# Projection that starts without a setup stage, ScalarE normalisation, parts stored per unit, early expert and stack loads

**Profile.** The page is one execution under the profiler, slowest core; times in us unless marked ns, Lnnn a source line. Parts: engine busy times, 40 slices in busy tenths (PEclk is TensorE's granted clock), DMA queues, the critical chain, the costliest instruction groups (busy, mean ns, idle before and its releaser), DMA issues.

```text
span 1034.1 us, 17051 instructions
## 1 busy us (share of the span) xinstructions
PE 871.4 (84%) x5074; PEld 466.5 (45%) x5074; DVE 625.0 (60%) x1903; ACT 531.1 (51%) x1238; POOL 410.6 (40%) x494
## 2 busy tenths in 40 slices
PE   0887907798789999999999999999999988899886
PEld 0776701222145555555554555555555433343333
DVE  4766558777446565655656565655655666777423
ACT  2344500365445555555555555555555655666663
POOL 5233507578123333324333333324243234344453
PEclk9998955699689999999999999999999998999998
DMA  6444484679922616161431616162341436563353
GB/s 176 153 167 160 152 143 42 102 94 133 116 37 59 91 43 98 45 95 47 82 64 50 101 38 97 42 97 52 74 73 43 88 107 137 130 131 107 114 152 97
DMA packets 102277, 98.96 MB, mean 96 GB/s; under 512 B 40992, under 2 KB 81184, under 8 KB 102192
## 3 DMA queue, kind: packets, MB, share of 16 engines
q1 hardware_dynamic: 88976, 74.70, 37.9%
q0 software_dynamic: 8992, 19.03, 7.3%
q10 hardware_dynamic: 4224, 4.19, 1.2%
HBM read 63.00 MB, written 34.48 MB: 94 GB/s over the span
## 4 chain that ended last, share of the span: by engine, by line
PE 57%; DVE 8%; DMA 7%; ACT 6%; issue 5%; SPq 2%; POOL 1%; DVEq 0%; ACTq 0%; POOLq 0%
PE ps_gu L1088 13%; PE ps_o L1070 12%; PE ps_s L1056 10%; PE ps_ring L1030 8%; PE ps_gu L1103 6%; ACT prob L887 3%; DMA we<-heads_scratch 3%; DVE masked_out L908 3%; DMA q_stack<-max_part 2%; PE ps_x L1097 2%; PE ps_ring L1040 2%; PE ps_gu L1138 1%; PE ps_x L1080 1%; DMA slot_in<-xn_scratch,ids 1%; DVE neg_max L906 1%
## 5 line engine op out<-in xcount | busy, mean ns | idle before, releaser
L887 ACT ACTIVATE prob<-ps_s 128x512 f32<-128x512 f32 (+3 forms) x768 | 364.7, 494 | 348.3 <-PE ps_s L1056 343.0
L908 DVE CUSTOM_DVE_ANT_0 masked_out<-ps_ring,mask_b 128x256 bf16<-128x256 f32 (+3 forms) x512 | 233.7, 489 | 150.8 <-PE ps_ring L1030 142.3
L1056 PE MATMUL ps_s<-q_stack,k_stack 99*128 99x512 bf16 (+3 forms) x768 | 256.6, 341 | 28.7 <-ACT prob L887 18.8
L1030 PE MATMUL ps_ring<-k_stack,q_stack 96*128 96x512 bf16 (+3 forms) x768 | 242.1, 350 | 23.2 <-PEq L363 11.3
L906 DVE TENSOR_REDUCE neg_max<-ps_ring 128x1 f32<-128x512 f32 x256 | 172.8, 689 | 93.1 <-PE ps_ring L1030 86.8
L1088 PE MATMUL ps_gu<-we,sx 128*128 x576 | 171.2, 389 | 8.3 <-ACT sx L833 6.9
L1070 PE MATMUL ps_o<-prob,v_ext 128*32 128x512 f32 (+3 forms) x1536 | 169.6, 516 | 0.0
L1056 PEld LDWEIGHTS ps_s<-q_stack,k_stack 99*128 99x128 bf16 x768 | 74.7, 98 | 161.3 <-ACT prob L887 95.0
L810 POOL TENSOR_SCALAR_AFFINE_SELECT prob<-prob 128x512 f32<-128x512 f32 x128 | 81.2, 639 | 164.3 <-ACT prob L887 162.8
L764 POOL DMA_INDIRECT y_scratch<-slot_out,ids x72 | 72.0, 1000 | 137.0 <-ACT slot_out L850 131.0
L1030 PEld LDWEIGHTS ps_ring<-k_stack,q_stack 96*128 96x128 bf16 x768 | 72.2, 100 | 105.7 <-DVE neg_max L906 28.8
(11 more groups left out here) (156 smaller groups left out, 1007.9 us busy)
## 6 DMA issues: line engine op xcount, KB each, us to landing
parts_scratch<-part SPq DMA_DIRECT2D x96, 128.0 KB, 1.9
q_stack<-parts_scratch SPq DMA_DIRECT2D x96, 128.0 KB, 6.9
k_stack<-parts_scratch SPq DMA_DIRECT2D x96, 128.0 KB, 7.4
we<-y_scratch SPq DMA_DIRECT2D x32, 256.0 KB, 2.8
we<-in_x SPq DMA_DIRECT2D x8, 512.0 KB, 4.7
xn_scratch<-xn ACTq DMA_DIRECT2D x8, 512.0 KB, 3.4
we<-in_x SPq DMA_DIRECT2D x32, 128.0 KB, 2.2
out<-we SPq DMA_DIRECT2D x32, 128.0 KB, 1.7
```

The lines of the kernel that those rows point to most:

```text
L887: nc.scalar.activation(prob[:, s % P_SETS, h, :w], ps_s[:, U % S_BANKS, :w], ACT.Exp, scale=SCALE).then_inc(exp_done, 1)
L908: last = nc.vector.tensor_tensor_reduce(masked_out[:, slot, w * r:w * (r + 1)], src[:, r], m["mask_b"][:, SW - w:], -1.0, -MASKED, ALU.add ...
L1030: last = nc.tensor.matmul(ps_ring[:, slot, w * r:w * (r + 1)], q_stack[:PR, n % STACKS, h + r, P * j:P * (j + 1)], k_stack[:PR, n % STACKS ...
L1056: nc.tensor.matmul(ps_s[:, U % S_BANKS, :w], k_stack[:SR, n % STACKS, h, P * i:P * (i + 1)], q_stack[:SR, n % STACKS, h, first:first + w], ...
```

**Old kernel.**

| what | value |
|---|---|
| time, median of 3 runs | 1028.15 us (1024.4 to 1031.18) |
| the profiled execution's own time | 1035.81 us |
| its span | 1034.1 us |
| PE, DVE, ACT, POOL busy over the span | 84%, 60%, 51%, 40% |
| chain that ended last: PE, DVE, DMA, ACT | 57%, 8%, 7%, 6% |
| idle of PE before the expert transposes (ps_x L1097), x144 | 12.5 us, ended by DVE inner L970 |
| parts_scratch<-part stores | 96 of 128 KB |
| expert weights (in_Wg, in_Wu, in_Wd) | 24 loads of 256 KB |

**Computes.**

```python
xn = _layernorm(x)
q, k, v = split_heads(xn @ Wq + bq), split_heads(xn @ Wk + bk), split_heads(xn @ Wv + bv)
attn = softmax(where(causal, q k^T / sqrt(16), -inf));  heads = attn v
x + (heads @ Wo + bo) + sum over the two best experts e of w_e * ((clip(silu(xn Wg[e]), -7, 7) * (xn Wu[e])) @ Wd[e])
```

**Change tried.** The setup stage is gone: the projection's own block loads the rows of round 0 first, then the weights slice by slice, and splits each slice when it lands. The rows are normalised in place by ScalarE, with scale and shift from VectorE. The three bf16 parts of a unit are stored by one transfer of 384 KB as soon as the third is made, 32 in all. The weights of expert n are fetched after round n, where x and the raw weights have left their place; the stacks of group 0 are fetched after round 3 and of group 1 after round 5, and routing fetches those of group 2. Four places of the expert schedule move later by up to a tenth of a tile's interval. The other edits put the constants, the semaphores and the buffers where the joined block needs them.

```diff
+def project_phase(nc, m, a, xn_dram, parts_dram, slots_dram):
...
+        space = m["we"][:].rearrange("p e c w -> p (e c w)")
+        x_all = space[:, -TILES * C:].rearrange("p (n j c) -> p n j c", n=NSUP, j=SUP)
+        w_raw = space[:, :KC * (WO + C)].rearrange("p (k c) -> p k c", k=KC)
+        x_view = a["x"].rearrange("b (n j p) c -> p (b n) j c", p=P, j=SUP)
         xn_view = xn_dram.rearrange("(n j p) c -> p n j c", p=P, j=SUP)
-        parts_view = parts_dram.rearrange("r a b (k p) (h t) -> r a k h p b t", p=P, t=SW)
+        parts_view = parts_dram.rearrange("r a b (k p) (h t) -> a k h p b r t", p=P, t=SW)
         units = [(q, k) for q in range(2) for k in range(KC)]
-        PARTS_STORED = 16 * 3 * len(units)
+        slices = [slice(0, C), slice(C, 2 * C), slice(2 * C, WO)]
...
+            def load_w(name, at, signal):
+                w = a[name]
+                sp.dma_start(w_raw[:, :, at:at + w.shape[1]], w.rearrange("(k p) c -> p k c", p=P)).then_inc(signal, 16)
+            def load_x(n):
                 wait(sp, x_loaded[n % 2], 16 * (n // 2))
                 sp.dma_start(x_all[:, n], x_view[:, n]).then_inc(x_loaded[n % 2], 16)
-            def body(it, last):
-                for par in range(2):
-                    n = 2 * it + par
-                    wait(sp, part2_ready, 4 * (n + 1))
-                    for r in range(3):
-                        for q, k in units:
-                            sp.dma_start(parts_view[r, q, k, par][:, bass.ds(it, 1)],
-                                         part[:, par, r, q, k].rearrange("p (o t) -> p o t", o=1)).then_inc(stored[par], 16)
-            rounds(sp, body)
-            for par in range(2):
-                sp.wait_ge(xn_stored[par], 16 * NSUP // 2)
-                sp.wait_ge(stored[par], PARTS_STORED * NSUP // 2)
-        def root(n, par):
-            nc.scalar.wait_ge(mv_ready, n + 1)
-            nc.scalar.activation(std[:, par], mv[:, par, :, 1], ACT.Sqrt, bias=m["eps"][:, 0:1]).then_inc(std_ready, 1)
+            load_x(0)
+            load_w("Wq", 0, w_loaded[0])
+            load_w("Wk", C, w_loaded[1])
+            load_x(1)
+            load_w("Wv", 2 * C, w_loaded[2])
+            load_w("Wr", 3 * C, w_loaded[2])
+            for n, v in enumerate((a["bq"], a["bk"])):
+                sp.dma_start(m["qk_bias"][:, n, :], v.rearrange("(k p) -> p k", p=P),
+                             allow_slow_non_contiguous=True).then_inc(bias_loaded, 16)
+            for n, v in enumerate((a["bv"], a["bo"])):
+                sp.dma_start(m["row_bias"][:, n, :], v.rearrange("(o c) -> o c", o=1).broadcast_to([P, C])).then_inc(bias_loaded, 16)
+            load_w("Wo", WO, w_loaded[3])
+            for n in range(2, NSUP):
+                load_x(n)
+            for n in range(NSUP):
+                par, it = n % 2, n // 2
+                for u, (q, k) in enumerate(units):
+                    sp.wait_ge(part2_ready, 4 * n + u + 1)
+                    sp.dma_start(parts_view[q, k, par][:, it], part[:, par, :, q, k]).then_inc(stored[par], 16)
+                sp.wait_ge(xn_stored[n], 16)
+                sp.wait_ge(w_lo_ready, 4)
+                load_expert(sp, a, n, m["we"][:, n], m["experts_loaded"])
+                if n in (3, 5):
+                    for i in range(2):
+                        sp.wait_ge(stored[i], 16 * len(units))
+                    for p in range(len(Q_PARTS)):
+                        load_stack(sp, m, parts_dram, n // 2 - 1, p)
...
+            def weights(i):
+                act.wait_ge(w_loaded[i], 32 if i == 2 else 16)
+                if i < 3:
+                    nc.scalar.activation(w_hi[:, :, slices[i]], w_raw[:, :, slices[i]], ACT.Copy).then_inc(w_hi_ready, 1)
+                else:
+                    nc.scalar.activation(m["wo_hi"][:], w_raw[:, :, WO:], ACT.Copy).then_inc(w_hi_ready, 1)
+            def root(n, par):
+                act.wait_ge(mv_ready, n + 1)
+                nc.scalar.activation(std[:, par], mv[:, par, :, 1], ACT.Sqrt, bias=m["eps"][:, 0:1]).then_inc(std_ready, 1)
+            def normalise(n, par):
+                act.wait_ge(shift_ready, n + 1)
+                for j in range(SUP):
+                    last = nc.scalar.activation(x_all[:, n, j], x_all[:, n, j], ACT.Identity,
+                                                scale=rstd[:, par, j:j + 1], bias=shift[:, par, j:j + 1])
+                last.then_inc(xn_ready, 1)
             def hi(n, par):
                 act.wait_ge(xt_in_psum, n + 1)
                 wait(act, v_in_psum, SUP * (n - 1))
                 nc.scalar.activation(xt_hi[:, par], ps_xt[:], ACT.Copy).then_inc(hi_ready, 1)
-                act.dma_start(xn_view[:, bass.ds(n, 1)], xn[:, par:par + 1]).then_inc(xn_stored[par], 16)
+                act.dma_start(xn_view[:, n:n + 1], x_all[:, n:n + 1]).then_inc(xn_stored[n], 16)
...
+                        if u == 1 and not last:
+                            normalise(n + 2, par)
...
+            weights(0)
+            weights(1)
             root(0, 0)
+            normalise(0, 0)
+            weights(2)
             root(1, 1)
             hi(0, 0)
-            rounds(act, body)
+            normalise(1, 1)
+            weights(3)
+            act.wait_ge(bias_loaded, 16 * 4)
+            for it in range(NSUP // 2):
+                body(it, it == NSUP // 2 - 1)
...
-            def normalise(n, par, it):
+            def scales(n, par):
                 dve.wait_ge(std_ready, n + 1)
                 nc.vector.reciprocal(rstd[:, par], std[:, par]).then_inc(rstd_ready, 1)
                 dve.wait_ge(rstd_ready, n + 1)
-                wait(dve, xt_in_psum, n - 1)
-                wait(dve, xn_stored[par], 16 * it)
-                for j in range(SUP):
-                    last = nc.vector.tensor_scalar(xn[:, par, j],
-                                                   x_all[:, n, j],
-                                                   mv[:, par, j, 0:1], rstd[:, par, j:j + 1], ALU.subtract, ALU.mult)
-                last.then_inc(xn_ready, 1)
+                nc.vector.scalar_tensor_tensor(out=shift[:, par], in0=mv[:, par, :, 0], scalar=-1.0, in1=rstd[:, par],
+                                               op0=ALU.mult, op1=ALU.mult).then_inc(shift_ready, 1)
...
-                        wait(dve, part2_ready, 4 * (n - 1))
-                        nc.vector.scalar_tensor_tensor(out=rest[:, par, q, k], in0=ps_qk[:, q, k],
+                        wait(dve, part2_ready, 4 * (n - 1) + u + 1)
+                        nc.vector.scalar_tensor_tensor(out=rest[:, q, k], in0=ps_qk[:, q, k],
                                                        scalar=m["qk_bias"][:, q, k:k + 1], in1=part[:, par, 0, q, k],
...
+            nc.vector.memset(m["eps"][:], EPS)
+            moments(0, 0, 0)
+            scales(0, 0)
+            low_weights(0)
+            low_weights(1)
+            moments(1, 1, 0)
+            scales(1, 1)
             lo(0, 0)
+            low_weights(2)
+            low_weights(3)
+            dve.wait_ge(bias_loaded, 16 * 4)
             rounds(dve, body)
...
-                            xn[:, par, j, k * P:(k + 1) * P], m["ident"][:])
+                            x_all[:, n, j, k * P:(k + 1) * P], m["ident"][:])
...
+                        if begin and k == 0:
+                            pe.wait_ge(w_lo_ready, q + 1)
...
+                    if begin:
+                        transposes(1, 1)
+                        pe.wait_ge(w_lo_ready, 3)
...
-            for n in range(2):
-                for part in range(len(Q_PARTS)):
-                    load_stack(sp, m, parts_dram, n, part)
+            for part in range(len(Q_PARTS)):
+                load_stack(sp, m, parts_dram, 2, part)
+            for par in range(2):
+                sp.wait_ge(m["parts_stored"][par], 16 * 2 * KC * NSUP // 2)
...
-H_TURN, H_COPY, DOWN = expert_slots(1.5), expert_slots(1.55), [expert_slots(v) for v in (1.8, 1.9)]
-Y_COPY, SEND = expert_slots(1.95), expert_slots(2.1)
+H_TURN, H_COPY, DOWN = expert_slots(1.6), expert_slots(1.65), [expert_slots(v) for v in (1.85, 1.92)]
+Y_COPY, SEND = expert_slots(1.97), expert_slots(2.1)
...
-                    if s == 0 and n < SPREAD_FROM:
+                    if s == 0 and 0 < n < SPREAD_FROM:
...
-                    if n < 2 and s % 3 == 1:
-                        load_expert(sp, a, 4 * n + s // 3, w_moe[:, 4 * n + s // 3], w_loaded)
```

More of the change, by code:

```diff
@@ L51 @@
 WO = 3 * C + E
+TWO_ONES = float(np.array(0x3F803F80, np.uint32).view(np.float32))
 def wait(engine, semaphore, value):
@@ L71, in semaphores, with load_expert @@
     return [stack.enter_context(nc.semaphore(n)) for n in names.split()]
-def load_expert(sp, a, e, w_raw, loaded):
+def load_expert(sp, a, e, we, loaded):
     for w, at in ((a["Wg"], 0), (a["Wu"], I), (a["Wd"], 2 * I)):
[L77 to L95, removed]
-            for n in range(2):
[L97 to L128, removed]
-            for par in range(2):
```

(129 more changed lines are left out.)

5 lines of the change are left out of this document (1 added, 4 removed).

**Effect.** Run time went down by 1.5%.

The kernel took 1014.79 us (median of 4 runs, 1013.37 to 1020.07); beside it the kernel before took 1027.91 us. The ratio is 0.9852, 95% interval [0.9816, 0.9888]: 13.1 us less. The time lies outside the predicted range, 962 to 1004 us.

The account below looks back on a forecast made before the run. The prediction took waits lying one after another on the path to bound the kernel: start, projection, first two and a half core groups. Gains of 16, 4, 5, 18, 4 and 3 sum to 50 us, less 4: 982 us, range 962 to 1004.

Parts of the forecast that it names:

- the 16 us of the start: Start: with rows loaded before weights, the first transpose comes at 11 us in place of TensorE's 27.5 us wait; saves 16 us.
- the 4 us of the projection: Projection: TensorE's 13.2 us wait for VectorE's copies of v shrinks as ScalarE takes 1.6 us a round; 4 us.
- the case that the stack loads delay the stores: Projection: 13 us stack loads delay stores over two rounds, stalls cost TensorE its clock; kernel 1040 us, chance of slower 0.04.
- The stores per unit: End of the projection: 4 us pass with no engine busy while the parts drain; stores per unit save 5 us.
- 18 us of waits: Core: waits of 7.9 and 11.9 us for maxima and 10.7 us for gathered rows fall to some 4 us each.
- 4 us of clock: Core, first groups: a clock that falls less gives 4 us.
- The deduction of 4 us for a nearly full queue: Projection: 6.3 MB of experts and 3 MB of stacks nearly fill the queue, late stores can hold ScalarE; 4 us off.
- The expert places, 3 us: Core: later places of the expert schedule take away part of the 12.5 us before the expert transposes; 3 us.

**Why the prediction was wrong.**

Gains of 50 us less a deduction of 4 were forecast, and 13.1 us were measured. The single edits named below were timed in the second set of runs, where the kernel before took 1041 us and the changed kernel 1017.4 us; the traces of the kernel before and of the changed one, without further edit, are of the first set.

**The main cause.** The start came 16.4 us earlier (first transposes at 11.1 us, 27.5 before), and the projection gave all of it back: its last low part of x was made at 111.9 us, 111.7 before. The four normalising passes, moved to ScalarE, stood between the second and the third unit (piece of q or k) of a round, 2.06 us in the middle of the chain from ScalarE's first part over VectorE's rest and copies of v to TensorE. With these passes moved to the end of the round and nothing else changed, a round in the middle took 11.4 us in place of 14.1, the last low part came at 95.4 us in place of 110.9, and the kernel took 1007.2 us in place of 1017.4. With the transposes of round 1 put back ahead of the products of round 0 as well, it came at 89.3 us and the kernel took 995.65 us, 21.8 us less. So the 16 us of the start and the 4 us of the projection that were forecast were there to be had; the order in two queues took them. What is left as gain comes from behind the projection: in the profiled pair 4.4 us up to the scores of group 0, 11.0 us from there to those of group 3, 7.7 us to those of group 11, and 1.7 us lost behind.

**The step that failed: "VectorE loses about 1.6 us of work a round, and ScalarE, busy for 12.4 of 30 us, can take it", 4 us.** A busy share says how much an engine can take, not where in its queue it fits. VectorE did lose the work (19.9 to 16.4 us busy from 75 to 105 us), and waited for ScalarE in its place. TensorE's wait for the copies of v grew from 13.2 to 24.0 us instead of shrinking. The four passes also took 2.06 us on ScalarE where VectorE had needed 1.38 us. The Trainium skill, page "ScalarE: Activation LUTs", section "What ACT_TABLE_LOAD costs", gives an activation 186 ns and 0.833 ns an element, about 93 ns more for each operand that is a column of one value per partition, and an overlap of about 93 ns between neighbours. An estimate from these figures for four passes of 256, with scale and bias from memory, is 2.06 us, and the trace agrees: 0.587 us a pass and 2.06 us for the four.

**The clock made the late copies dearer.** The passes took 2.06 us, but their move gave 2.7 us a round. In a round with a 3.2 us wait the v matmuls behind it started 0.22 us apart, at a granted clock of 0.50, and 0.12 us apart in one with a wait of 0.99 us; over 75 to 105 us the granted clock was 0.89 with the passes in the middle and 1.00 with them at the end. That the rest of the 2.7 us is the clock's is read from this; no run holds the clock apart from the wait. The Trainium skill, page "TensorE: Matmul & The Clock Gate", section "HAM oscillation — how this bites in real kernels", describes a loop in which the wait for a DMA in every iteration throttles the array again, so that the next burst starts cold. The trace agrees on the half rate behind a wait, 0.50 from 62.3 to 65.7 us; here the wait is for VectorE's copies. The prediction named a loss of clock only for the case that the stack loads delay the stores.

**The start, 16 us: right in size, but not carried to the end.** Two things were overlooked: the passes above, and that round 0 has an order of its own, with the transposes of round 1 behind 24 products. VectorE idled 6.8 us there. With that order alone undone, the last low part came 6.3 us earlier and the kernel took 5.4 us less, the latter with overlapping intervals.

**The stores per unit, 5 us at the end of the projection.** From the last projection matmul to the first maxima the trace went from 28.0 to 24.6 us. In the second set it was 27.0 us, and 21.2 us with the experts and stacks fetched late. That fits stores that shorten the end and early fetches that take much of it away; no run put the stores back alone.

**The core, 18 us of waits and 4 us of clock.** This is the second step that failed. From the scores of group 0 to those of group 3 it was 139.7 us before and 128.7 after in the profiled pair, 11 us where 22 were forecast. TensorE's busy time there fell from 120.5 to 114.4 us for the same matmuls (mean granted clock 0.90 and 0.96), so the term for the clock was about met, and by that estimate the waits gave some 5 us and not 18. They were added as if each stood alone and would shrink to 4 us. The first maxima still waited 6.5 us. In the kernel before, the maxima's 11.85 us covered the time in which the last scatter landed (13 us after its issue); with that wait gone, the scatter (7.70 us), a load of row numbers (9.94 us, about what it took before) and the gather behind it (2.76 us) stand on the path themselves. Fetching the experts and stacks late again made the kernel 4.8 us slower, with overlapping intervals; if that is more than noise, it is what the early fetch is worth, net of its cost at the end of the projection.

**The deduction of 4 us for a nearly full queue.** Inside the rounds the traffic cost hardly anything: with the fetches taken out of the projection (DMA share 0.41 in place of 0.97) the last low part came 0.9 us earlier. The fetches cost 5.8 us right behind the projection, and the traces show where. All engines leave the projection together, and SyncE still had the last stores and the last expert's three loads to issue. Routing's first instruction came 6.9 us after the last projection matmul, and 1.2 us after it with the fetches taken out. With both orders put right the gap is 8.5 us, so this is the next place to look.

**The expert places, 3 us: the mechanism was right, the size was off.** The prediction took only a part of the wait before the expert transposes, and it went entirely: 10.9 us from 330 to 800 us with the old places put back, nothing with the later ones. 4 us came back as another wait, and from the scores of group 3 to those of group 11 the kernel took 7.8 us less. The timed difference, 1028.7 to 1017.4 us, is 11.3 us, but 3.7 us between the two traces lie in group 0, ahead of every expert tile, so some 8 us is what the traces show as the places' own.

**What stays open.** In the first set the change gained 13.1 us, in the second 24.3 us (1041.7 to 1017.4); the profiled pair of the first set, 21.4 us apart, lies nearer the second. The changed kernel's trace in the second set shows longer waits for small transfers, but no trace of the kernel before was taken there, so why that kernel is the more sensitive of the two was not settled. Nor do the places (11.3 us) and the early fetch (4.8 us) add up to 24.3 us there.

**What to carry to other kernels.**

Work moved to a less busy engine costs what it delays there: look for the instruction behind it in that engine's queue and for who waits for it, and put the moved work where that engine would next idle, here the end of the round. A lead won at the start has to be followed stage by stage, since a loop that is slower by 1.4 us a round and a first round in another order give 16 us back unseen. Waits that overlap in time are not to be added: taking one away uncovers the other. And where all engines leave a stage together, work that a queue still has to issue holds all of them.

**What the runs showed of the hardware.**

The same program waited 6.51 us for the first maxima's transfers of 8 KB in the first set of runs and 8.69 us in the second. The kernel before took 1027.9 us in the one and 1041 us in the other, the changed kernel 1014.8 and 1017.4 us. So times of the two sets were not mixed in the ratios above.

A load of 1 KB took 9.94 us where SyncE had issued it behind twelve stack loads. In the kernel before, the load issued ahead of the twelve took 3.5 us and the one behind them 10.7 us. The Trainium skill, page "DMA: Bandwidth & Descriptors", section "Queues, rings and completion order", says that each DMA engine consumes the descriptors of a ring in ring order, and these loads agree with that.
